# Other work lists for the sixteen slots of a state-space scan

## The chip, the cores and the metric

The kernel runs on one core of one Trainium2 chip. A core has a matrix engine (PE in the profile), a vector engine (DVE), a scalar engine for activation functions (ACT), a general engine (POOL) and a queue engine (SP) that here only starts transfers. Each engine works through its own list of instructions strictly in the order in which they are written; the engines meet only at semaphores. The metric is the device time of one execution in microseconds, taken as the median of several.

## The reference, cut to what matters

Four layers follow one another on 1024 tokens of 512 values: a state-space layer (a scan in chunks, as in Mamba-2), a linear layer with routed low-rank parts, an attention layer and a second linear layer; each is followed by a residual sum and a layer norm. Only the first is touched here. Cut to its core:

```
proj = einsum('bsd,ed->bse', x, in_proj_w)            # gate, hBC, dt
hBC  = silu(conv4(hBC) + conv_b)                      # hs, B, C
dt   = clip(softplus(dt + dt_bias), 0, 100)
A_cum = cumsum(dt * -exp(A_log), within a chunk of 128)
L    = exp(segsum(A_dt))
Y_diag = einsum('bzlhn,bzshn,bhzls,bzshp->bzlhp', C, B, L, hs * dt)
states = einsum('bzlhn,bhzl,bzlhp->bzhpn', B, exp(A_cum[-1] - A_cum), hs * dt)
Y_off  = einsum('bzlhn,bzhpn,bhzl->bzlhp', C, carried states, exp(A_cum))
g    = (Y_diag + Y_off + hs * D) * silu(gate)
out  = rmsnorm(g, in 8 groups) * norm_w
return einsum('bsi,oi->bso', out, out_proj_w)
```

There are 128 heads of 64 values in 8 groups, 2 sequences of 512 tokens, and 4 chunks of 128 tokens in each sequence.

## The kernel before, in words

The scan takes one group of 16 heads after the other, in two halves of 8 heads. For each half and each of the 8 token tiles there is one step, so a group has 16 steps. The first group is written out, the other seven are a hardware loop, and what is left over of the last group is written out behind it.

Every product that needs full precision is made of three matmuls on numbers split into a high and a low part (`split3`, lines 73 to 75). So each weight piece is loaded by a transfer (`load`), its high part is made on ACT and its low part on POOL, or on DVE for the pieces of the output weights (`split`). A group has 14 pieces; pieces 6, 7, 12 and 13 are output weights (`wo_h`, `wo_l`), piece 12 and 13 those of the second half.

One step s runs through these items, spread over the engines:

- `tile0`, `tile`: four products (two k each) that make one tile of `hs` in a bank `pj`; ACT moves it out (L638), DVE adds three shifted taps of the convolution (L707), ACT applies Silu (L642). `bc0`, `bc` and `bcsilu` do the same for B and C, four times in a group.
- `gate0`, `gate`: the gate's product; ACT applies Silu (`sgate`, L664).
- `hturn`: PE turns `hs` into the bank `tb`; DVE makes `xdt` (L733) and, where a state is needed, `xdec` (L737); ACT copies it to `hst` (L671); POOL makes the skip part `yb` (L791).
- `decay0`, `decay1`: POOL subtracts (`M`, L799, from the rows `srow` that a transfer brings), ACT applies Relu (`relu0`, `relu1`, L675) and Exp (L679), DVE multiplies by `cbm` (L743).
- `off`, `diag`, `state`: the products of the scan (L579, L588, L596), each followed by a DVE item (L748, L753, L758/L761); `carry` on POOL (L805). `bturn` and `cb` turn B and make the product of C and B, twice in a group.
- POOL adds the parts (`off`, L809) and multiplies by the gate (`gate`, L815; semaphore `gated`).
- `turn`: PE turns the result into `gb` (L602); ACT makes its high part `gh` (L683) and DVE its low part `gl` (L764); ACT also squares it (`square`, L690).
- `project0`, `project`: the output product in the bank `ob`. ACT copies it to `gacc` for the first half (L695), DVE adds it for the second (L768, L771).

The order of all this is written down in a table for each engine (`PE_SLOT`, `ACT_SLOT`, `DVE_SLOT`, `POOL_SLOT`, `SP_SLOT`). A slot is a stretch in which each engine runs through its table once; there are sixteen, numbered -6 to 9. An entry is an item and a lag: `("project", -2)` means that in slot s the item of step s - 2 is done. `SPLIT_SLOT` tells in which slot each of the 14 pieces is split and whether at the place `split0` or `split1`. `scan_order` turns the tables into the lists, with the steps of the next group or of the one before wrapped around. Each engine waits in `stages` for exactly the counts that its item needs.

Of PE's waits these matter here. `project0` of step i waits for the output weights, for `gl` of step i and for the bank `ob`:

```
lo_ready(pe, g, 7 if i < 8 else 13)
after(pe, gl_ready, g, STEPS, i)
after(pe, ob_read, g, STEPS, i - 1)
```

`turn` waits for `gated` of its step, `hturn` for the Silu of the last of four tiles and for `tb` to be free, `state` for `xdec` and for the bank `ya`, `cb` for `tb` behind `bturn`.

Of the kernel before, what the change touches and what calls it, by code (L numbers as in the profile page):

```python
# [79 lines left out]
def prologue(nc, K, D):  # L80


    with ExitStack() as st:
# [129 lines left out]
        def _(act):  # L213
# [3 lines left out]
            for k in range(KD):  # L217
# [25 lines left out]


FIRST_SLOT = -6
SPLIT_SLOT = [(-6, 0), (-6, 1), (-5, 1), (-3, 1), (-1, 0), (-1, 1), (1, 0), (1, 1), (2, 1), (4, 1), (7, 0), (7, 1), (9, 0), (9, 1)]
LOAD_SLOT = [-6, -6] + [slot for slot, _ in SPLIT_SLOT[:-2]]
BC_SLOT, TURN_SLOT, BEGIN_SLOT = [-4, -3, 0, 1], [-1, 3], [-6, 2]
AHEAD = NZ

PE_SLOT = [("tile0", 0), ("tile", 0), ("bturn", 0), ("off", 0), ("diag", 0), ("bc0", 0), ("bc", 0), ("project0", -1),
           ("project", -1), ("state", 0), ("gate0", 1), ("cb", 0), ("gate", 1), ("hturn", 1), ("turn", 0)]
ACT_SLOT = [("split0", 0), ("turn", -1), ("split1", 0), ("hturn", 0), ("gate", 0), ("relu0", 1), ("square", -1), ("tile", 0),
            ("relu1", 1), ("bturn", 0), ("bc", 0), ("decay0", 1), ("decay1", 1), ("silu", 0), ("project", -1), ("bcsilu", 0)]
DVE_SLOT = [("decay0", 0), ("state", -1), ("xdec", 0), ("hturn", 0), ("decay1", 0), ("split0", 0), ("project", -2), ("turn", -1),
            ("split1", 0), ("off", 0), ("diag", 0), ("tile", 0), ("bc", 0), ("cb", 0)]
POOL_SLOT = [("gate", -1), ("rms", -2), ("decay0", 1), ("decay1", 1), ("split0", 0), ("hturn", 0), ("split1", 0), ("carry", 0),
             ("off", 0)]
SP_SLOT = [("begin", 0), ("load", 0), ("rows", 2)]

SOME_STEPS = {"off": OFFS, "xdec": STATES, "state": STATES, "carry": CARRIES}
SLOT_TABLES = {"split": [slot for slot, _ in SPLIT_SLOT], "load": LOAD_SLOT, "bc": BC_SLOT, "bc0": BC_SLOT, "bcsilu": BC_SLOT,
               "bturn": TURN_SLOT, "cb": TURN_SLOT, "begin": BEGIN_SLOT}


def count_of(what):
    return len(SLOT_TABLES[what]) if what in SLOT_TABLES else STEPS


def scan_order(slot_items):  # L270

    order = []
    for slot in range(FIRST_SLOT, FIRST_SLOT + STEPS):
        for name, lag in slot_items:
            what = name[:5] if name in ("split0", "split1") else name
            if what in SLOT_TABLES:
                for n, at in enumerate(SLOT_TABLES[what]):
                    if (at - slot) % STEPS == 0 and (what == name or SPLIT_SLOT[n][1] == int(name[-1])):  # L280
                        order.append((what, n if at == slot else n - count_of(what)))
            else:
                s = slot + lag + (AHEAD if what in ("tile0", "tile", "silu") else 0)
                if s % STEPS in SOME_STEPS.get(what, range(STEPS)):
                    order.append((what, s))
    return order


PE_ORDER, ACT_ORDER, DVE_ORDER, POOL_ORDER, SP_ORDER = (scan_order(x) for x in (PE_SLOT, ACT_SLOT, DVE_SLOT, POOL_SLOT, SP_SLOT))
PROJ_USES = [x for x in PE_ORDER if x[0] in ("tile0", "bc0", "gate0")]  # L290
# [1534 lines left out]
```

## Time and profile before

| | |
|---|---|
| median of 3 runs | 2976.13 us (2974.08 to 2977.84) |
| the profiled execution's own time | 2968.85 us |
| its span | 2967.0 us |
| the scan in that span | from the first matmul at 96.67 us to the last at about 1754 us |
| PE busy, whole span | 2809.9 us (95%) |
| DVE, ACT, POOL busy | 1833.7, 1764.8, 1264.3 us (62%, 59%, 43%) |
| granted clock of PE | 0.983 on the mean |

A row of the timeline gives the start in microseconds from the span's start, the length, the engine, the line of the kernel and the tiles written and read; in brackets stands how long the engine sat idle before, and who ended that. Matmuls are pipelined, so a matmul's length overlaps with the next one: what one costs is the distance between two starts.

### The profile page before, as it was taken

The numbers are of one execution on the slowest core, as the hardware profiler recorded it, in microseconds if no ns is written. First come the engines' busy times: TensorE is split into PE (matmuls) and PEld (weight loads), VectorE is DVE, ScalarE is ACT, GpSimd is POOL, SyncE is SP. The second block draws the span as 40 slices with busy tenths as digits, with TensorE's granted clock in tenths as the row PEclk, the third lists the DMA queues.
The fourth block names the chain that finished last, engine by engine and source line by source line (L and its number), as shares of the span: only waits on it lengthen the run. The fifth ranks groups of instructions, "written<-read, shape, count | busy, mean of one in ns | idle before, by whom it ended". The sixth has DMA issues, their size and how long they took to land. (4 is left out here: it accounts for less than half of the span.)

```text
span 2967.0 us, 51120 instructions
## 1 busy us (share of the span) xinstructions
PE 2809.9 (95%) x16712; PEld 2234.2 (75%) x16712; DVE 1833.7 (62%) x3154; ACT 1764.8 (59%) x3137; POOL 1264.3 (43%) x1226
## 2 busy tenths in 40 slices
PE   3599999999999999999999977999999999999997
PEld 3477777777777777777777766888888888888875
DVE  4267767767667667577677655545555555555555
ACT  1387777777777777777877742434444434434433
POOL 0257666667576666666675653111020201111003
PEclk9799999999999999999999988999999999999999
DMA  2322222222221222222222111101010101001001
GB/s 71 109 74 89 74 86 75 74 75 78 90 69 71 74 89 74 89 72 74 82 86 74 58 47 36 36 29 36 21 50 14 50 14 43 29 28 37 20 15 47
DMA packets 65692, 175.20 MB, mean 59 GB/s; under 512 B 15536, under 2 KB 22064, under 8 KB 65456
## 3 DMA queue, kind: packets, MB, share of 16 engines
q1 hardware_dynamic: 65456, 172.32, 16.9%
q8 instruction: 116, 1.90, 0.3%
q14 instruction: 120, 0.98, 0.1%
HBM read 166.98 MB, written 5.31 MB: 58 GB/s over the span
## 5 line engine op out<-in xcount | busy, mean ns | idle before, releaser
L1510 ACT ACTIVATE probs<-a_s,nmax 128x128 f32<-128x128 f32 (+3 forms) x256 | 135.1, 528 | 383.6 <-DVE nmax L1545 383.4
L799 POOL TENSOR_TENSOR M<-srow,cf 128x512 f32<-128x512 f32 x256 | 280.1, 1114 | 102.5 <-DMA srow<-scratch_s_row 102.5
L707 DVE SCALAR_TENSOR_TENSOR hs<-pj,cw,hs 128x511 f32<-128x511 f32 (+2 forms) x384 | 286.0, 745 | 55.7 <-ACT hs L638 46.7
L791 POOL TENSOR_TENSOR yb<-hst,cf 128x512 f32<-128x512 f32 x128 | 142.1, 1110 | 291.1 <-ACT hst L671 269.8
L73 PE MATMUL pj<-xh,whs_h 128*128 128x512 f32 x512 | 213.4, 417 | 43.9 <-POOL whs_l L784 29.7
L73 PE MATMUL pj<-wg_h,xh 128*128 128x512 f32 x512 | 239.9, 469 | 1.4 <-POOL wg_l L784 1.4
L1380 POOL TENSOR_TENSOR awo_l<-araw,awo_h 128x1024 fp32r<-128x1024 f32 x16 | 39.9, 2491 | 468.5 <-ACT awo_h L1376 468.5
L743 DVE TENSOR_TENSOR M<-M,cbm 128x512 f32<-128x512 f32 x256 | 218.1, 852 | 22.4 <-issue 15.0
L73 PE MATMUL ob<-wo_h,gh 128*128 128x512 f32 x512 | 212.8, 416 | 17.6 <-DVE wo_l L715 8.7
L683 ACT ACTIVATE gh<-gb 128x512 fp32r<-128x512 f32 x128 | 76.3, 596 | 220.9 <-PE gb L602 220.8
L1551 DVE TENSOR_TENSOR pT_l<-a_t,pT_h 128x128 fp32r<-128x128 f32 (+3 forms) x256 | 124.3, 486 | 131.3 <-ACT pT_h L1517 131.3
L75 PE MATMUL pj<-xh,whs_l 128*128 128x512 f32 x512 | 202.9, 396 | 0.0
L74 PE MATMUL pj<-xl,whs_h 128*128 128x512 f32 x512 | 202.6, 396 | 0.0
L75 PE MATMUL ob<-wo_h,gl 128*128 128x512 f32 x512 | 202.2, 395 | 0.0
L74 PE MATMUL ob<-wo_l,gh 128*128 128x512 f32 x512 | 201.9, 394 | 0.0
L75 PE MATMUL pj<-wg_h,xl 128*128 128x512 f32 x512 | 200.9, 392 | 0.0
L74 PE MATMUL pj<-wg_l,xh 128*128 128x512 f32 x512 | 200.7, 392 | 0.0
L588 PEld LDWEIGHTS yd<-xdt,M 128*64 128x64 f32 x4096 | 130.1, 138 | 85.2 <-issue 84.2
L815 POOL TENSOR_TENSOR yb<-yb,sgate 128x512 f32<-128x512 f32 x128 | 169.4, 1323 | 48.1 <-DVE yb L753 35.4
L737 DVE TENSOR_TENSOR xdec<-tb,cf 128x512 f32<-128x512 f32 x96 | 66.2, 690 | 166.6 <-PE tb L573 166.6
L679 ACT ACT_TABLE_LOAD x128 | 164.2, 1283 | 2.3
L675 ACT ACTIVATE M<-M 128x512 f32<-128x512 f32 x256 | 162.6, 635 | 2.2 <-POOL M L799 2.2
(270 smaller groups left out, 8378.6 us busy)
## 6 DMA issues: line engine op xcount, KB each, us to landing
srow<-scratch_s_row SPq DMA_DIRECT2D x128, 512.0 KB, 4.8
raw<-in_scan_pieces SPq DMA_DIRECT2D x96, 512.0 KB, 3.3
araw<-in_attention_pieces SPq DMA_DIRECT2D x64, 512.0 KB, 3.2
raw<-in_bc_pieces SPq DMA_DIRECT2D x16, 256.0 KB, 2.6
scratch_coef<-coef SPq DMA_DIRECT2D x1, 2624.0 KB, 9.0
cf<-scratch_coef SPq DMA_DIRECT2D x16, 164.0 KB, 3.9
x_raw<-in_xT SPq DMA_DIRECT2D x1, 2048.0 KB, 8.1
acc<-in_x SPq DMA_DIRECT2D x1, 2048.0 KB, 14.0
```

What stands on the lines that cost most here:

```text
L73: pe.matmul(out, sh, mh, start=first and i == 0, stop=False)
L74: pe.matmul(out, sh, ml, start=False, stop=False)
L75: done = pe.matmul(out, sl, mh, start=False, stop=last and i == n - 1)
L588: done = pe.matmul(yd[rows, h * HP:(h + 1) * HP], M[(2 * i + a) % 4][:, j, rows], xdt[i % 2][:, h, :], start=True, stop=True)
L675: act.activation(flat(M[n % 4][:, :, :]), flat(M[n % 4][:, :, :]), ACT.Relu).then_inc(e_relu, 1)
L679: act.activation(flat(M[n % 4][:, :, :]), flat(M[n % 4][:, :, :]), ACT.Exp, scale=-1.0).then_inc(e_ready, 1)
L707: dve.scalar_tensor_tensor(out[:, shift:], bank[:, 0:SEQ - shift], w[:, 3 - shift:4 - shift], out[:, shift:], ALU.mult, ALU.add).then_inc( ...
L743: dve.tensor_tensor(M[n % 4][:, :, :], M[n % 4][:, :, :], cbm[:, b, i % NZ, :].unsqueeze(1).broadcast_to([P, 4, P]), ALU.mult).then_inc(m_ ...
L791: pool.tensor_tensor(yb[i % 4][:, :, :], hst[i % 2][:, :, :], coef(half, SKIP, 0), ALU.mult).then_inc(skip_ready, 1)
L799: pool.tensor_tensor(M[n % 4][:, :, :], srow[i % 2][:, 4 * a:4 * a + 4, :], cf[half][:, at:at + 4].unsqueeze(2).broadcast_to([P, 4, P]), A ...
L815: pool.tensor_tensor(flat(yb[i % 4][:, :, :]), flat(yb[i % 4][:, :, :]), sgate[i % 2][:, :], ALU.mult).then_inc(gated, 1)
L1510: act.activation(probs[i % NZ][:, :], sb_[i % 2][:, 0:width], ACT.Exp, bias=nmax[:, i:i + 1], accum_out=rsum[:, i:i + 1]).then_inc(s_read[ ...
```

## The change

Nothing is added or taken out; the same items stand at other places of the slot, and three of the fourteen pieces are split in another slot (piece 3 one slot earlier, pieces 8 and 9 one slot later; their transfers move with them, since `LOAD_SLOT` is made from `SPLIT_SLOT`).

```diff
-SPLIT_SLOT = [(-6, 0), (-6, 1), (-5, 1), (-3, 1), ..., (2, 1), (4, 1), (7, 0), (7, 1), (9, 0), (9, 1)]
+SPLIT_SLOT = [(-6, 0), (-6, 1), (-5, 1), (-4, 0), ..., (3, 1), (5, 1), (7, 0), (7, 1), (9, 0), (9, 1)]
```

The other tables, each in the order of the slot: on PE, `state` and `cb` now stand between the two halves of the output product, `bturn` behind `diag`, and `turn` ahead of `hturn`. On ACT, both splits stand ahead of `turn`, the copy of `ob` moves from the slot's end to the start of the next slot, `gate` stands ahead of `hturn`, `relu1` ahead of `tile`, and `square` (and `bc`) between `decay0` and `decay1`. On DVE, `decay0` and `state` move from the start of a slot to the end of the one before, `decay1` stands first, `split0` before `hturn`, `xdec` behind `xdt`, and `split1` ahead of `turn`. On POOL, `carry` stands ahead of `split1`.

ACT, at the seam of slots 8 and 9 in the loop, before: `wo_h` is the high part of pieces 12 and 13, `gh` the high part of the turned result, `hst` the copy of the turned `hs`.

```order
L679 ACTIVATE M<-M 128x512 x2
L642 ACT_TABLE_LOAD
L642 ACTIVATE hs<-hs 128x512
L695 ACTIVATE gacc<-ob 128x512
L47 ISA
L627 ACTIVATE wo_h<-raw,nw 128x512 x2
L683 ACTIVATE gh<-gb 128x512
L627 ACTIVATE wo_h<-raw,nw 128x512 x2
L47 REGISTER_ALU
L671 ACTIVATE hst<-tb 128x512
L664 ACTIVATE sgate<-pj 128x512
```

The same place now:

```order
L679 ACT_TABLE_LOAD
L679 ACTIVATE M<-M 128x512
L690 ACTIVATE yb,ssq<-yb 128x512
L679 ACTIVATE M<-M 128x512
L642 ACT_TABLE_LOAD
L642 ACTIVATE hs<-hs 128x512
L695 ACTIVATE gacc<-ob 128x512
L47 ISA
L627 ACTIVATE wo_h<-raw,nw 128x512 x4
L683 ACTIVATE gh<-gb 128x512
L664 ACTIVATE sgate<-pj 128x512
```

The two halves of `wo_h` moved together ahead of `gh`, `sgate` went ahead of `hst`, and the square `L690` came between the two Exp; there is still one table load ahead of the Exp and one ahead of the Silu.

DVE, slot 9 in the loop, before: `wo_l` is the low part of pieces 12 and 13.

```order
L758 COPY prev<-ya 128x512
L737 TENSOR_TENSOR xdec<-tb,cf 128x512
L733 TENSOR_TENSOR xdt<-tb,cf 128x512
L743 TENSOR_TENSOR M<-M,cbm 128x512
L47 REGISTER_ALU
L715 SCALAR_TENSOR_TENSOR wo_l<-raw,nw,wo_h 128x512 x2
L764 TENSOR_TENSOR gl<-gb,gh 128x512
L47 REGISTER_ALU
L715 SCALAR_TENSOR_TENSOR wo_l<-raw,nw,wo_h 128x512 x2
L748 TENSOR_TENSOR hst<-ya,cf 128x512
L753 TENSOR_TENSOR yb<-yd,yb 128x512
```

The same place now:

```order
L758 COPY prev<-ya 128x512
L743 TENSOR_TENSOR M<-M,cbm 128x512
L47 REGISTER_ALU
L715 SCALAR_TENSOR_TENSOR wo_l<-raw,nw,wo_h 128x512 x2
L733 TENSOR_TENSOR xdt<-tb,cf 128x512
L737 TENSOR_TENSOR xdec<-tb,cf 128x512
L47 REGISTER_ALU
L715 SCALAR_TENSOR_TENSOR wo_l<-raw,nw,wo_h 128x512 x2
L764 TENSOR_TENSOR gl<-gb,gh 128x512
L748 TENSOR_TENSOR hst<-ya,cf 128x512
L753 TENSOR_TENSOR yb<-yd,yb 128x512
```

The first `wo_l` moved ahead of the two items that need the turned `hs`, and `gl` moved behind the second `wo_l`.

## Rows read from the trace of the kernel before

**Rows 1.** The page's first part: engine, busy us, share, instructions.

```profile
PE 2809.9 (95%) x16712; PEld 2234.2 (75%) x16712; DVE 1833.7 (62%) x3154; ACT 1764.8 (59%) x3137; POOL 1264.3 (43%) x1226
```

**Rows 2.** Busy time by stage of the scan; after the engines, granted clock, transfers.

```profile
100.00:300.00 200.00, 186.18 (x1159) 144.47 (x1158) 126.02 (x179) 144.03 (x221) 110.00 (x97) 0.97 0.22 76
300.00:500.00 200.00, 198.33 (x1319) 154.33 (x1318) 142.41 (x200) 154.73 (x243) 131.07 (x126) 1.00 0.23 79
...
1700.00:1760.00 60.00, 43.92 (x295) 32.80 (x294) 35.68 (x54) 28.61 (x46) 35.36 (x64) 0.96 0.06 15
```

**Rows 3.** PE's waits in the scan: total us, times, longest.

```profile
PE ob L73 <- DVE wo_l L715: 8.7, 8, 1.2
PE ob L73 <- DVE gl L764: 5.1, 3, 1.7
...
PE pj L73 <- issue: 4.1, 6, 1.0
...
PE pj L73 <- ACT sgate L664: 0.7, 1, 0.7
PE tb L573 <- ACT hs L642: 0.5, 1, 0.5
```

**Rows 4.** Timeline of PE, ACT and DVE around slot 9 of one group.

```profile
656.81 1.15 PE L588 MATMUL yd<-xdt,M 128*64 128x64 f32 x32
659.04 0.51 PE L73 MATMUL ob<-wo_h,gh 128*128 128x512 f32 x1 [1.08 <-DVE wo_l L715]
...
650.61 0.63 ACT L642 ACTIVATE hs<-hs 128x512 f32<-128x512 f32 x1
651.15 0.58 ACT L695 ACTIVATE gacc<-ob 128x512 f32<-128x512 f32 x1
651.63 1.33 ACT L627 ACTIVATE wo_h<-raw,nw 128x512 fp32r<-128x512 f32 x2
653.31 0.60 ACT L683 ACTIVATE gh<-gb 128x512 fp32r<-128x512 f32 x1 [0.36 <-PE gb L602]
653.81 1.32 ACT L627 ACTIVATE wo_h<-raw,nw 128x512 fp32r<-128x512 f32 x2
...
654.68 1.41 DVE L715 SCALAR_TENSOR_TENSOR wo_l<-raw,nw,wo_h 128x512 fp32r<-128x512 f32 x2
...
656.61 2.38 DVE L715 SCALAR_TENSOR_TENSOR wo_l<-raw,nw,wo_h 128x512 fp32r<-128x512 f32 x2
```

**Rows 5.** Timeline, slot 8: POOL's rows arrive late; ACT behind it.

```profile
643.29 2.08 POOL L799 TENSOR_TENSOR M<-srow,cf 128x512 f32<-128x512 f32 x2 [2.99 <-DMA srow<-scratch_s_row]
...
646.22 0.62 ACT L675 ACTIVATE M<-M 128x512 f32<-128x512 f32 x1
```

**Rows 6.** ACT from 300 to 1700 us: total and mean, then idle before.

```profile
L679 ACT ACT_TABLE_LOAD x111 | 142.4, 1283 | 2.0
...
L683 ACT ACTIVATE gh<-gb 128x512 fp32r<-128x512 f32 x110 | 65.6, 596 | 177.8 <-PE gb L602 177.8
```

**Rows 7.** Timeline, an ordinary slot: its first matmul, DVE at `ya`, PE at `state`.

```profile
618.32 0.48 PE L73 MATMUL pj<-xh,whs_h 128*128 128x512 f32 x1
...
622.20 0.69 DVE L748 TENSOR_TENSOR hst<-ya,cf 128x512 f32<-128x512 f32 x1 [1.55 <-PE ya L579]
...
626.07 1.02 PE L596 MATMUL ya<-xdec,Btok 128*128 128x512 f32 x2
```

**Rows 8.** Timeline, slot 7, the densest on POOL.

```profile
638.68 1.62 POOL L815 TENSOR_TENSOR yb<-yb,sgate 128x512 f32<-128x512 f32 x1
...
640.95 0.60 PE L573 MATMUL tb<-ident,hs 128*128 128x128 f32 x4
```

**Rows 9.** Timeline, the first group (133 to 155 us) and behind the loop (1707 us on).

```profile
133.31 0.50 PE L73 MATMUL pj<-wg_h,xh 128*128 128x512 f32 x1 [1.44 <-POOL wg_l L784]
...
1708.87 0.68 DVE L764 TENSOR_TENSOR gl<-gb,gh 128x512 fp32r<-128x512 f32 x1
...
1741.22 1.28 ACT L664 ACT_TABLE_LOAD   x1
```

## What the lists do to the time: the prediction

> **What bounds the kernel now.** I began with the busy times of the page. PE is busy 95% of the whole span, the next engine 62% [rows 1]. An average hides the stages, so the second look was the same table by stage. In the middle of the scan PE is busy 198.33 of 200 us at full granted clock, ACT 154.73, DVE 142.41, POOL 131.07 [rows 2]. The reader is to see three things in these rows: the steady scan is bound by PE to within 1%; the ramp at its start leaves 13.8 us of 200 idle, the end behind the loop 16.1 of 60; and no other engine is close to its limit. The change moves items and neither adds nor removes one, so PE's work stays. What the lists can win is PE's idle time, and what they can lose is new idle time on PE. Everything else is bookkeeping on engines that have room.
>
> So the third view was the list of PE's waits within the scan [rows 3]. One wait comes back in every group: the output product waits for the low part of the output weights, 8.7 us in 8 waits, one a group. The 5.1 us behind `gl` are three waits behind the loop, where there are no tiles of a next group to fill in. The "issue" idle of up to 1.0 us at the first matmul of the loop body is the seam of the hardware loop; it stays, as the loop does. The rest are single waits of the first group.
>
> **The wait for the output weights, 8 times.** In the timeline of slot 9, PE's `diag` starts at 656.81 and the output product at 659.04 after 1.08 us of idle, so it would have started at 657.96 [rows 4]. It is released by the second `wo_l`, 656.61 + 2.38 = 658.99. The chain ahead of that: ACT finishes the Silu (650.61), copies `ob` (651.15), makes the first pair of `wo_h` (651.63), idles 0.36 us for PE's `gb`, makes `gh` (653.31), and only then the second pair of `wo_h`, done 655.13. On DVE the first `wo_l` stands behind three items that need the turned `hs`, and `gl` stands before the second.
>
> In the new order both pairs of `wo_h` stand ahead of `gh`. Two bounds for ACT's start of them. The early one is the present 651.63: a pair takes 651.63 to 652.96, the four together about 2.65, and `gh` would start at 654.28. The late one adds what slot 8 can lose: `relu1` now stands ahead of `tile` and needs the second `M` of POOL, which ends at 643.29 + 2.08 = 645.37 since its rows come late [rows 5]. Then `relu1` and `tile` end their turns by 646.6; table load 1.28, Exp, square, Exp (about 0.6 each), table load 1.28 give the Silu at about 651.0 and `wo_h` at about 652.05, 0.4 later than now, and `gh` at about 654.7.
>
> DVE then: first pair of `wo_l` as soon as the first pair of `wo_h` is there (653.0 or 653.4), 1.4 us; `xdt` and `xdec`, 0.6 each by their distance; second pair 1.4 us; `gl` 0.7 with what lies between. By the early bound the pair ends at about 657.1 and `gl` at 657.7, before 657.96: no wait. By the late bound they end at 657.5 and 658.15: a wait of about 0.2, counted with the 0.05 us of the semaphore. So the 1.08 us shrink to between 0 and 0.25, and what ends the wait is then `gl`, not `wo_l`. I take 0.15, nearer to the late bound because slot 8 does show the late rows: 8 x (1.08 - 0.15) = 7.4 us. The worst I can bound from rows is that ACT loses another whole `wo_h` pair (1.3 us), for instance because piece 13 is not yet loaded: then nothing is won, 0 us. The best is all of [rows 3]'s 8.7.
>
> **The single waits.** In the first group `cb` now stands ahead of the gate product. PE waits there 1.44 us for `wg_l` [rows 9] and 0.5 us for the Silu [rows 3]; `cb` (0.82 us from start to start) goes into the first wait, and `relu1` leaves the stretch between `tile` and the Silu on ACT, which is 0.5 us of work. I count 0.5. The wait for `sgate`, 0.7 us [rows 3], goes, since `sgate` no longer stands behind `hst`: 0.7. Behind the loop, the three waits for `gl`: now DVE does `xdec`, `xdt`, `M`, two items of the output and then `gl` at 1708.87 [rows 9]. `M` moves ahead (0.6 won), but `xdt` starts 0.35 later since `hturn` now stands behind `turn`: 0.25 each, 0.75 together. Against that, ACT there has to load the Silu table, 1.28 us, ahead of `sgate`, and that load now stands ahead of `hst` as well [rows 9]; only in the last step does it reach PE, by about 0.4. Net 0.35. Below nothing: if that table load reached PE in each of the four steps behind the loop it would cost 4 x 0.4 = 1.6 and make this part -0.8.
>
> **The moved items that I cost at nothing.** All rest on cover that could fail.
> `turn` ahead of `hturn`: `gb` comes 0.44 us earlier, `tb` 0.35 later. ACT waits for `gb` in nearly each slot, 177.8 us over 110 items, 1.6 each [rows 6], so ACT has room ahead of `gh` for the split (1.05 us) and the copy of `ob` (0.5) that now stand there. `hst` and what POOL makes of it come about 0.35 later, covered by the 1.55 us that DVE waits for `off` in an ordinary slot [rows 7]. PE's `turn` needs POOL's `gated`: in slot 7 it ends at 638.68 + 1.62 = 640.30, PE's turning starts at 640.95 [rows 8], now with `turn` first; that is the smallest margin found, 0.65 us instead of 1.1, and no loss.
> `state` inside the output product: it starts 626.07 - 618.32 = 7.75 us into the slot [rows 7], now six matmuls of 0.23 earlier, at 6.35. The item that frees `ya` ends at 622.20 + 0.69, 4.6 into the slot [rows 7], and `xdec` before that. The matmuls of `state` stay.
> `bturn` behind `diag`, `cb` behind half of the output product: ACT's copy lies between them; by the same distances it ends about 0.6 us before `cb` would start.
> Pieces 8 and 9 a slot later: POOL has them ready more than 4 us before their first product for piece 9, and before the end of its slot for piece 8. Piece 9's transfer order makes `srow` late in slot 6 by 0.8 us, which ACT's queue absorbs.
> The loop's seam: DVE's first item behind it is `M`, not two items; nothing on PE depends on it.
>
> **A rule against this change.** ACT's list now puts `square` and, in four slots, an Identity between the two Exp. The table loads take 1283 ns each, and 111 of them stand ahead of an Exp in 1400 us, one a slot [rows 6], and as many ahead of a Silu. The lists shown with the change have the same two loads. The Trainium skill (ScalarE: Activation LUTs, Rules for kernel authors) says to group by table set and to finish one set before switching; its section Table sets adds that cheap functions are part of every set. By the first sentence alone each slot would pay for two more switches, by the second for none; the lists agree with the second, so nothing is added to the sum.
>
> **The sum.** 7.4 + 0.5 + 0.7 + 0.35 = 8.95, say 9.0 us less. The profiled execution took 2968.85 us (1.85 outside its span of 2967.0), so 2959.9. The median of the runs is 7.3 us above that execution; the same distance gives 2967.1, which I round to 2967.5.
>
> **The rivals.**
> (1) The wait only changes its owner. For it: three items of ACT and DVE now stand ahead of `gl`, and my late bound has `gl` as the last. If ACT or DVE is another 0.8 us late, the output product waits 1.0 for `gl` where it waited 1.08 for `wo_l`. Against it: the bounds above. Gain 1 to 3 us, time about 2974: no change that can be told.
> (2) Slower. `hturn` now queues behind `turn` on PE, so a late `gated` holds both and the next tile. The place is slots 7, -1, 5 and -5, where POOL makes a weight's low part (2.4 us) ahead of the sum and the gate. It decides where POOL's gate ends more than 0.65 us later than now in slot 7 [rows 8], or more than about 1.3 in slot 5, to which piece 9 has moved. If each is passed by another 0.5 us, this costs 4 x 0.5 x 8 = 16 us; with 7.4 won back at slot 9, 2976 + 16 - 9 = 2983. For it: ACT makes two splits ahead of `gh`, `sgate` and `hst` in slots 7 and -1, about 1.0 later for `gh`, 0.6 for `hst`. Against it: POOL is then still busy with the first low part, so `hst` is not what it waits for.
> (3) More table loads, by the rule above taken alone: two of 1.28 us in each of 128 slots. ACT would go from 155 to about 196 of 200 us and Silu would come after `hturn` needs it, 1.5 us or more in four slots a group: 48 us, about 3015. Against it speak the lists.
>
> **How the numbers follow.** A measurement of this kernel can tell about 0.2%, 6 us, from no change. Forecast (4 to 12 us won) 0.62; rival 1 (no more than 4 us either way) 0.27; rival 2 0.10; rival 3 0.01. The edge at 6 us cuts the lower end off the forecast, 0.03, and rival 1 is all within: faster 0.59, same 0.30, slower 0.11. The range goes from 2960, all of the group waits and the single waits gone and a run scatter of 2 us, to 2978, where rival 1 with scatter lies; the forecast's own range is 2963 to 2972.
>
> **What would show it.** In the profile after: PE's wait behind `wo_l` gone from the list, one of 0 to 0.3 us behind `gl` in slot 9 in its place; PE's busy time unchanged, 2810 us; as many table loads as before; ACT's wait for `gb` down from 1.6 a slot. A new line in PE's waits for `yb` L815 or `hst`, eight times or more, would be rival 2; a wait of 1 us for `gl` in each group rival 1. I am wrong if PE's idle in 200 us of the steady scan is not about 0.7 to 1 us instead of the 1.7 now [rows 2].

## The result, and the profile after

The changed kernel takes 2959.33 us (median of 5 runs, 2957.80 to 2961.55), the kernel before 2976.13 on the same chip (5 runs, 2973.66 to 2977.84). The ratio is 0.9944, 95% interval 0.9933 to 0.9955. It is faster by about 17 us where 8.6 were forecast, and 2959.33 lies just under the range that began at 2960. (One run of an experiment below, 3207 us at a granted clock of 0.84, was disturbed and is left out of its ratio.) The profiled execution of the changed kernel took 2959.57 us with a span of 2957.8; the sum of the steps alone had been 2959.9. So the sum came out and the time did not, and both halves of that sentence need an explanation.

The first part of the page after, to set beside [rows 1]:

```profile
PE 2807.2 (95%) x16712; PEld 2235.5 (76%) x16712; DVE 1880.9 (64%) x3154; ACT 1776.7 (60%) x3137; POOL 1301.8 (44%) x1226
```

Counts are the same. PE's busy time is the same to 0.1%. DVE is busy 47 us longer and POOL 38 us longer with the same number of instructions. That fits with more of their instructions lying side by side (the rows on `wo_l` below show what that does to one kind), but no run isolates it. Neither engine is close to its limit.

Busy time by stage, after, to set beside [rows 2]: window, its length, then PE, PE's weight loads, DVE, ACT, POOL, then granted clock, share and rate of the transfers.

```profile
100.00:300.00 200.00, 188.65 (x1163) 146.75 (x1162) 128.29 (x179) 145.22 (x221) 113.09 (x98) 0.95 0.26 86
300.00:500.00 200.00, 199.26 (x1327) 155.62 (x1326) 149.75 (x201) 156.62 (x242) 136.03 (x126) 1.00 0.23 77
500.00:700.00 200.00, 199.54 (x1330) 155.95 (x1329) 148.10 (x200) 157.89 (x244) 134.98 (x126) 1.00 0.24 79
...
1100.00:1300.00 200.00, 197.86 (x1323) 154.60 (x1322) 148.90 (x199) 155.90 (x242) 134.37 (x125) 1.00 0.23 74
```

PE's idle time in 200 us was 1.7 before. It is 0.5 and 0.7 in two of these windows and 2.1 in another: the gain is not the same in each group. Over 300 to 1700 us the mean is 1.25, not the 0.7 to 1 that I had named as the test. PE's waits in the scan, after (total us, times, longest), to set beside [rows 3]:

```profile
PE pj L73 <- issue: 4.7, 6, 1.1
PE ob L73 <- DVE gl L764: 4.3, 3, 1.4
PE ob L73 <- issue: 4.0, 4, 2.2
...
PE gb L602 <- POOL yb L815: 2.1, 1, 2.1
PE ob L73 <- DVE wo_l L715: 1.7, 2, 1.0
```

The wait for `wo_l` fell from 8.7 us in eight waits to 1.7 in two. Two more waits of slot 9 stand under "issue" for `ob` (0.58 and 0.45 us), a name without an owner, so the list alone makes the wait look smaller than it is. The wait for `sgate` is not in the list, and the three waits for `gl` behind the loop became a little shorter. The seam of the loop (issue for `pj`) stayed. The wait of `turn` for POOL's `gated` in the last step grew: it was 0.90 us before.

The wait in slot 9 can be read more exactly from the distance between the first matmul of `diag` and the first of the output product: 1.08 us without a wait, as in the group around 656 us of the changed kernel.

```profile
655.16 1.15 PE L588 MATMUL yd<-xdt,M 128*64 128x64 f32 x32
656.24 0.50 PE L73 MATMUL ob<-wo_h,gh 128*128 128x512 f32 x1
```

What such a distance has above 1.08 us, in the eight groups in turn:

| kernel | slot 9, eight groups | the four behind the loop |
|---|---|---|
| before | 1.15 in five, 1.16, 1.16, 1.24 | 1.87, 1.87, 1.87, 1.68 |
| after | 0 in four; 0.75, 0.66, 1.11, 0.53 | 1.51, 1.51, 1.50, 0.90 |

Slot 9 gives back 9.3 - 3.05 = 6.2 us. The timeline of a group of the changed kernel that still waits, around 856 us (POOL, ACT, DVE, PE), answers [rows 4, 5]:

```profile
843.38 2.04 POOL L799 TENSOR_TENSOR M<-srow,cf 128x512 f32<-128x512 f32 x2 [3.71 <-DMA srow<-scratch_s_row]
...
845.45 0.63 ACT L675 ACTIVATE M<-M 128x512 f32<-128x512 f32 x1 [0.37 <-POOL M L799]
...
851.14 0.63 ACT L642 ACTIVATE hs<-hs 128x512 f32<-128x512 f32 x1
851.68 0.58 ACT L695 ACTIVATE gacc<-ob 128x512 f32<-128x512 f32 x1
852.16 2.55 ACT L627 ACTIVATE wo_h<-raw,nw 128x512 fp32r<-128x512 f32 x4
854.61 0.58 ACT L683 ACTIVATE gh<-gb 128x512 fp32r<-128x512 f32 x1
...
853.52 1.41 DVE L715 SCALAR_TENSOR_TENSOR wo_l<-raw,nw,wo_h 128x512 fp32r<-128x512 f32 x2 [1.93 <-ACT wo_h L627]
854.85 0.68 DVE L733 TENSOR_TENSOR xdt<-tb,cf 128x512 f32<-128x512 f32 x1
855.45 0.68 DVE L737 TENSOR_TENSOR xdec<-tb,cf 128x512 f32<-128x512 f32 x1
856.05 1.40 DVE L715 SCALAR_TENSOR_TENSOR wo_l<-raw,nw,wo_h 128x512 fp32r<-128x512 f32 x2
857.37 0.68 DVE L764 TENSOR_TENSOR gl<-gb,gh 128x512 fp32r<-128x512 f32 x1
...
858.15 0.47 PE L73 MATMUL ob<-wo_h,gh 128*128 128x512 f32 x1 [0.68 <-DVE wo_l L715]
```

This is the chain of the "late bound", item for item: rows late on POOL, ACT's Relu behind them, Silu, the copy, four `wo_h`, `gh`; then on DVE a pair of `wo_l`, `xdt`, `xdec`, the second pair, `gl`. The page names `wo_l`, which was done at 857.45; `gl` was done at 858.05 and PE starts 0.1 later. So `gl` ends the wait, as expected, though the row says otherwise: two semaphores, and the wrong one named.

How late the rows are decides which groups wait. In the slot ahead of slot 9, POOL waited for them 3.71, 3.61, 4.07 and 3.48 us in the four groups in which PE waits, and 1.61 to 1.79 us in the four in which it does not. This lateness differs between executions too. Two runs below leave ACT's, DVE's and SP's lists as in the changed kernel (e5, e9); PE waits 0.77 us in one group of the first and in none of the second, where POOL waited 1.42 to 2.76 us. So the 3.05 us are those of one execution.

### The profile page after: what moved, and what is told of

Read it like the earlier page. It is cut to its first block and busy times, and to the rows that moved or that the text cites. A ratio compares the mean times of both kernels' runs of the same rounds, so it can differ in the third digit from the quotient of the medians.

```text
span 2957.8 us, 51106 instructions
## 1 busy us (share of the span) xinstructions
PE 2807.2 (95%) x16712; PEld 2235.5 (76%) x16712; DVE 1880.9 (64%) x3154; ACT 1776.7 (60%) x3137; POOL 1301.8 (44%) x1226
## 5 line engine op out<-in xcount | busy, mean ns | idle before, releaser
L799 POOL TENSOR_TENSOR M<-srow,cf 128x512 f32<-128x512 f32 x256 | 297.9, 1184 | 87.8 <-DMA srow<-scratch_s_row 87.1
L791 POOL TENSOR_TENSOR yb<-hst,cf 128x512 f32<-128x512 f32 x128 | 154.6, 1207 | 270.8 <-ACT hst L671 247.9
L743 DVE TENSOR_TENSOR M<-M,cbm 128x512 f32<-128x512 f32 x256 | 258.6, 1020 | 9.4 <-issue 6.2
L73 PE MATMUL ob<-wo_h,gh 128*128 128x512 f32 x512 | 251.6, 491 | 10.0 <-DVE gl L764 4.3
L733 DVE TENSOR_TENSOR xdt<-tb,cf 128x512 f32<-128x512 f32 x128 | 88.4, 691 | 197.1 <-issue 143.4
L73 PE MATMUL pj<-wg_h,xh 128*128 128x512 f32 x512 | 200.0, 391 | 0.0
```

Source lines behind the costliest of these rows:

```text
L73: pe.matmul(out, sh, mh, start=first and i == 0, stop=False)
L743: dve.tensor_tensor(M[n % 4][:, :, :], M[n % 4][:, :, :], cbm[:, b, i % NZ, :].unsqueeze(1).broadcast_to([P, 4, P]), ALU.mult).then_inc(m_ ...
L791: pool.tensor_tensor(yb[i % 4][:, :, :], hst[i % 2][:, :, :], coef(half, SKIP, 0), ALU.mult).then_inc(skip_ready, 1)
L799: pool.tensor_tensor(M[n % 4][:, :, :], srow[i % 2][:, 4 * a:4 * a + 4, :], cf[half][:, at:at + 4].unsqueeze(2).broadcast_to([P, 4, P]), A ...
```

## The experiments

All were timed in five rounds beside the kernel before on the same chip. Medians of different chips are compared only through that kernel, which took 2973.7, 2974.0 and 2975.2 there (65 runs).

**The kernel before, once more** (e1). No edit.

> The kernel before, unchanged, profiled and timed once more. The first profiled execution took 2968.85 us, 7.3 us less than the median of its timed runs, while that of the kernel with the new lists (2959.57) agrees with its median. Theory A (the profiled execution of before was a lucky one, and executions of this order of work scatter between about 2969 and 2978): the new profile has another own time, about 2974 to 2977, and in it the idle time of PE in the scan is up to 8 us longer than in the first trace, at waits that can be named. Theory B (profiling itself changes the time of this order): the profiled execution is again near 2969 and the timed runs near 2976.

2974.08 against 2973.68, ratio 1.0007 [0.9997, 1.0017]. The trace matters more than the time. Slot 9 again waits 1.15 us a group, but from the first tile matmul to the scan's last addition it takes 1662.3 us where the first trace had 1659.6, and the layers behind take 1213.7 where the first trace had 1210.8. The execution from which I had made the sum (2968.85) was faster than all 65 others (lowest 2969.03). No wait accounts for it; stretches of lower granted clock do for most of it. In the scan, one such stretch lies behind the loop (1733.2 to 1736.6 us, clock 0.50): the step around it takes 12.8 us where the first trace had 11.3. The other place is the last layer. Below is the same stretch, 110 to 50 us ahead of the end, in four traces; the clock is the third number from the end, a mean over time at 2.4 GHz (1.0) and at 1.2 GHz (0.5). In this run:

```profile
2862.40:2922.40 60.00, 49.56 (x238) 39.70 (x238) 26.68 (x66) 16.54 (x45) 0.00 (x0) 0.89 0.05 18
```

In the first trace of before:

```profile
2857.00:2917.00 60.00, 49.11 (x251) 39.59 (x250) 28.50 (x72) 18.04 (x49) 0.00 (x0) 0.97 0.05 18
```

In the changed kernel:

```profile
2847.80:2907.80 60.00, 49.06 (x251) 39.53 (x250) 28.46 (x72) 18.07 (x49) 0.00 (x0) 0.97 0.06 18
```

In the run with the rows first (e7, below):

```profile
2848.20:2908.20 60.00, 49.59 (x235) 39.72 (x234) 25.28 (x62) 16.52 (x45) 0.00 (x0) 0.86 0.05 18
```

PE is busy as long in each, but at a clock of 0.97 it gets through 251 matmuls and at 0.89 or 0.86 through 235 to 238. None of the kernels differs there in a single instruction. Both traces that the prediction and its result rest on happened to be of the good kind.

**One list at a time** (e2, e3, e4). The kernel before with: PE's list alone; ACT's and DVE's lists; POOL's list and the splits.

```diff
-PE_SLOT = [("tile0", 0), ("tile", 0), ("bturn", 0), ("off", 0), ("diag", 0), ..., ("hturn", 1), ("turn", 0)]
+PE_SLOT = [("tile0", 0), ("tile", 0), ("off", 0), ("diag", 0), ..., ("turn", 0), ("hturn", 1)]
```

> Only PE's list is the new one; ACT, DVE, POOL and the splits stay as before. By the theory of the prediction PE's list wins nothing by itself: the wait for the output weights in slot 9 stays at 1.08 us, turn is 0.44 us earlier and state 1.4 us earlier, both under cover: 2976 within 2 us. Rival (PE's list is where the unexplained 8 us come from): 2968 or less.

> Only ACT's and DVE's lists are the new ones. By the theory of the prediction nearly the whole gain is here, since the wait for the output weights (8.7 us in 8 waits) goes by these two lists alone: 7 to 9 us less than before if the rest of the gain comes from elsewhere (2967 to 2969), and the whole 16 to 17 us less (2959 to 2960) if the unexplained part also lies with these two engines.

> Only POOL's list and the three slots of SPLIT_SLOT (pieces 3, 8 and 9, with their transfers) are the new ones. By the theory of the prediction this wins nothing: 2976 within 2 us, and the wait for the output weights is still there 8 times. Rival (the unexplained 8 us come from the transfers: with pieces 8 and 9 in slots 2 and 4 the rows for POOL come late, and the timed runs pay for it): about 2968.

| kernel | median | before there | ratio |
|---|---|---|---|
| PE's list | 2981.87 | 2973.68 | 1.0019 [1.0010, 1.0029] |
| ACT's and DVE's | 2963.65 | 2973.68 | 0.9962 [0.9949, 0.9976] |
| POOL's and the splits | 2974.87 | 2973.68 | 0.9999 [0.9990, 1.0008] |

PE's waits with its new list and the old ones elsewhere:

```profile
PE ob L73 <- DVE wo_l L715: 12.2, 8, 1.5
PE ob L73 <- DVE gl L764: 6.9, 4, 1.7
```

The wait for `wo_l` did not shrink, it grew to 1.59 us a group: PE comes earlier and DVE comes when it came before. In seven groups a slot of 12.5 us became 13.0 as well. Alone, PE's list is a loss, where I had expected no change. ACT's and DVE's lists alone already bring 10 us, about two thirds of the whole; slot 9 then waits 0.68 us in the first group and in no other. POOL's list and the shifted pieces do nothing that can be told from the scatter.

**State inside or behind the output product** (e5, e6). The changed kernel with `state` put back behind, and the kernel before with only `state` put inside.

```diff
-            ("state", 0), ("project", -1), ("gate0", 1), ("gate", 1), ("turn", 0), ("hturn", 1)]
+            ("project", -1), ("state", 0), ("gate0", 1), ("gate", 1), ("turn", 0), ("hturn", 1)]
```

```diff
-            ("project", -1), ("state", 0), ("gate0", 1), ("cb", 0), ("gate", 1), ("hturn", 1), ("turn", 0)]
+            ("state", 0), ("project", -1), ("gate0", 1), ("cb", 0), ("gate", 1), ("hturn", 1), ("turn", 0)]
```

> The new lists, but on PE the product `state` stands behind the whole output product again. Theory S (matmuls of `state` are 0.045 us cheaper where they stand between the two halves of the output product, seen in 12 of 16 slots of each trace that has PE's new list): an ordinary slot goes from 12.11 to 12.15 us and the whole kernel gets 12 x 8 x 0.045 = 4.3 us slower than the new lists, about 2963.5. Rival (the place of `state` is free; the shorter slots come from turn ahead of hturn or from the scatter of executions): slots stay at 12.11 and the time at 2959 to 2960.

> The kernel before with one edit: `state` stands between the two halves of the output product. Theory S: 0.045 us less in 96 slots, but the output weights in slot 9 come as late as before while PE is there a little earlier, so 8 waits grow by up to 0.1 to 0.4 each: 1 to 4 us less than before, and an ordinary slot at 12.11 to 12.12 us. Rival (free): the time of before within 1 us and slots of 12.15.

The first: 2961.50, ratio 0.9960 [0.9946, 0.9973]. The second: 2969.88 against 2973.99, ratio 0.9986 [0.9977, 0.9995], a gain of 4.1 us from one swap that removes no wait. The wait for `wo_l` stays, at 1.15 us. What changes is the length of a slot with a state. An ordinary one in the kernel before with `state` inside (PE):

```profile
618.58 0.48 PE L73 MATMUL pj<-xh,whs_h 128*128 128x512 f32 x1
...
624.93 1.02 PE L596 MATMUL ya<-xdec,Btok 128*128 128x512 f32 x2
625.39 0.79 PE L73 MATMUL ob<-wo_h,gh 128*128 128x512 f32 x1
...
627.17 0.39 PE L73 MATMUL pj<-wg_h,xh 128*128 128x512 f32 x1
...
630.68 0.48 PE L73 MATMUL pj<-xh,whs_h 128*128 128x512 f32 x1
```

From tile to tile 12.10. Over some thirty such slots the mean distances between starts are:

```
                          slot    state + next   11 gate matmuls   output matmuls
before                   12.165       1.086          0.231             0.232
before, again            12.165       1.087          0.231             0.232
before, state inside     12.115       1.091          0.227             0.231
after                    12.113       1.092          0.227             0.231
after, state behind      12.168       1.086          0.231             0.232
```

The `state` item costs the same in both places. What differs most are the gate's matmuls: each takes 0.231 us when they follow `state`, and 0.227 when they follow the output product. By the unrounded distances these eleven give 0.035 of the 0.05 us. Another 0.02 lies in the output product (before, one distance of 0.241 stands at its middle), and `state` takes 0.005 back. The three other kinds of slot with a state, 45 in all, get only 0.034 shorter. Over the 96 slots with a state this makes 4.2 us. Why the matmuls follow more slowly the runs don't show. The 15 slots with `bturn` and `cb` go from 12.51 to 12.49 us in each trace with PE's new list, another 0.4 us in all.

**Rows first** (e7). The changed kernel, with SP bringing the rows `srow` ahead of the next pieces.

```diff
-SP_SLOT = [("begin", 0), ("load", 0), ("rows", 2)]
+SP_SLOT = [("begin", 0), ("rows", 2), ("load", 0)]
```

> The new lists, but on SP the rows' transfer stands ahead of the loads of weight pieces in each slot. Theory R (what is left of the wait in slot 9, 3.05 us over four of eight groups, is there because the rows for POOL come late in slot 8, behind two weight pieces of the same queue, so that the second Relu, the tile, the Silu, `wo_h`, `wo_l` and `gl` are all late by the same amount): the wait in slot 9 goes in all groups and the time falls by about 3 us, to about 2956.5. Rival (it is ACT's own work that is too long there): the wait stays, 2959 to 2960. If the weight pieces are now late instead, slower by 1 us or more, with waits for `wg_l` or `whs_l` on PE.

2958.07, ratio 0.9946 [0.9933, 0.9960]. The extra distance in slot 9 is 0 in all eight groups. SP's queue in the changed kernel at the group of the timeline above:

```profile
833.20 3.73 SPq L504 DMA_DIRECT2D raw<-in_scan_pieces  x2
837.18 8.74 SPq L509 DMA_DIRECT2D srow<-scratch_s_row  x3
```

And with the rows first:

```profile
834.13 5.43 SPq L509 DMA_DIRECT2D srow<-scratch_s_row  x2
...
836.57 2.49 POOL L799 TENSOR_TENSOR M<-srow,cf 128x512 f32<-128x512 f32 x2
```

POOL no longer waits for the rows ahead of slot 9 in any group. That the late rows make the late chain late rests on the eight groups of one trace, in which PE waits exactly where POOL waited 3.48 us or more, and this run agrees. By itself the run proves less than it seems to: e9, below, keeps the old order on SP and has no wait in slot 9 either, because there the rows happened to come earlier. The groups of the loop take 201.4 us here and in e9 and 202.0 in the trace of the changed kernel. In the time the 3 us can't be told from the scatter.

**Both splits first, in the kernel before** (e8). Is it enough to bring the splits forward?

```diff
-ACT_SLOT = [("split0", 0), ("turn", -1), ("split1", 0), ("hturn", 0), ...
+ACT_SLOT = [("split0", 0), ("split1", 0), ("turn", -1), ("hturn", 0), ...
-DVE_SLOT = [..., ("split0", 0), ("project", -2), ("turn", -1), ("split1", 0), ...
+DVE_SLOT = [..., ("split0", 0), ("project", -2), ("split1", 0), ("turn", -1), ...
```

> The kernel before with one edit on ACT and one on DVE: `split1` stands ahead of `turn`. This is the smallest change that lets the second half of the output weights be ready early in slot 9. By the theory of the prediction it wins the greater part of the 9.3 us of waits: in slot 9 the last `wo_l` ends at about 657.5 instead of 658.99 and `gl` at 658.2 against 657.96, so about 0.3 us of wait is left in each group: 6 to 7 us less than before, about 2967.5. Rival (the wait only changes its owner, `gl`, and is 1 us long): within 2 us of before.

2979.43, ratio 1.0018 [1.0009, 1.0027]: slower, where I had expected 6 to 7 us less. The wait in slot 9 grew to 1.80 us in six groups (1.02 in two). DVE and POOL there:

```profile
860.97 4.31 DVE L715 SCALAR_TENSOR_TENSOR wo_l<-raw,nw,wo_h 128x512 fp32r<-128x512 f32 x4
865.20 0.68 DVE L764 TENSOR_TENSOR gl<-gb,gh 128x512 fp32r<-128x512 f32 x1
...
861.32 1.30 POOL L791 TENSOR_TENSOR yb<-hst,cf 128x512 f32<-128x512 f32 x1 [4.67 <-ACT hst L671]
863.31 1.42 POOL L805 TENSOR_TENSOR prev<-prev,cf 128x512 f32<-128x512 f32 x1 [0.70 <-PE ya L579]
```

Without DVE's other moves the first `wo_l` still stands behind `xdec`, `xdt` and `M`. (The prediction says that all three need the turned `hs`; `M` needs ACT's Exp.) All four then come in one piece and meet POOL's two multiplies: 4.31 us instead of two pairs at 1.4. `gl` is done at 865.88, and PE starts 0.1 later: the wait has gone over to `gl` and become longer, which was the rival of this run. One `wo_l` took 736 ns at least and 1534 at most in the changed kernel:

```profile
L715 DVE SCALAR_TENSOR_TENSOR wo_l<-raw,nw,wo_h x56: 736/746/1534, 351.3 to 1665.3; 128x512 fp32r<-128x512 f32 x56
```

The long ones lie beside a POOL instruction, as the 2.38 us pair of [rows 4] does. The Trainium skill (SBUF — State Buffer, section "SBUF: two separate sides") says that a DVE operation with two operands in SBUF and a GpSimd operation that reads SBUF exclude each other for a whole instruction; 746 against 1534 ns fits with that.

**ACT's list, DVE's list** (e10, e11), each alone in the kernel before (the lines of ACT and of DVE in the change).

> Only ACT's list is the new one. Theory C (what counts in slot 9 is where DVE's second `wo_l` and `gl` end, and DVE's old order puts both behind xdec, xdt, M and the first pair of `wo_l`, where POOL's multiply makes a pair 2.4 us long and not 1.4): the wait in slot 9 stays between 0.5 and 1.2 us in each group, so at most 4 us less than before, 2970 to 2975. Rival (ACT's order is the cause of the gain): 2967 or less.

> Only DVE's list is the new one. ACT still makes the second pair of `wo_h` behind `gh`, done at about 655.1 in slot 9, so `wo_l` can be ready at about 656.6 if POOL does not slow it; `gl` is behind it at 657.3, ahead of 657.96. By theory C the wait in slot 9 goes (8 to 9 us less than before, 2965) and the waits behind the loop shrink from 1.87 to 1.5. Rival (both lists are needed): a wait of 0.5 us or more is left in each group, 2969 or more.

ACT's: 2977.13, ratio 1.0008 [0.9999, 1.0016], slot 9 waits 0.97 to 1.45, a little above what I had expected. DVE's: 2965.13, ratio 0.9966 [0.9954, 0.9978], slot 9 waits 0.25 in six groups, 0.06 and 0.58 in the others. DVE's list is the change, as far as waits go; with ACT's list beside it the 0.25 goes too (e3). Behind the loop it does this (DVE):

```profile
1701.16 0.69 DVE L733 TENSOR_TENSOR xdt<-tb,cf 128x512 f32<-128x512 f32 x1 [1.55 <-issue]
1701.77 0.68 DVE L737 TENSOR_TENSOR xdec<-tb,cf 128x512 f32<-128x512 f32 x1
1702.37 0.68 DVE L768 TENSOR_TENSOR gacc<-ob,gacc 128x512 f32<-128x512 f32 x1
1703.08 0.75 DVE L771 SCALAR_TENSOR_TENSOR acc<-gacc,rms,acc 128x512 f32<-128x512 f32 x1
1703.75 0.68 DVE L764 TENSOR_TENSOR gl<-gb,gh 128x512 fp32r<-128x512 f32 x1
```

`M` no longer stands among the items between `xdt` and `gl`. The four waits there are 1.51, 1.16, 1.16 and 0.56 us.

**hturn ahead of turn** (e9). The changed kernel with PE's last two items swapped back.

```diff
-            ("state", 0), ("project", -1), ("gate0", 1), ("gate", 1), ("turn", 0), ("hturn", 1)]
+            ("state", 0), ("project", -1), ("gate0", 1), ("gate", 1), ("hturn", 1), ("turn", 0)]
```

> The new lists, but on PE `hturn` stands ahead of `turn` again. Theory D (turn first gives `gh`, and with it `gl`, an earlier start): behind the loop, where each of four steps waits 1.50, 1.50, 1.50 and 0.90 us for `gl`, the waits grow by 0.1 to 0.4 each, and the last `gl` of slot 9 stays as late as now: 0.5 to 1.5 us slower than the new lists, about 2960.5. Rival (DVE's list alone shortens these waits, since `xdt` comes later with turn first and that costs as much as `gh` wins): no change, 2959 to 2960, and the waits behind the loop at 1.5 or less.

2958.36, ratio 0.9949 [0.9937, 0.9961]. I had expected it to be slower; it can't be told from the changed kernel. Slot 9 has no wait in that trace. The waits for `gl` behind the loop are 1.50, 1.16, 1.16 and 0.56: with `hturn` first, `xdt` comes 0.35 us earlier, and in three of the four steps so does `gl`. But other waits take that back. PE's waits behind the loop in this run:

```profile
PE gb L602 <- POOL yb L815: 2.9, 1, 2.9
...
PE ya L596 <- DVE hst L748: 0.8, 2, 0.4
```

All of PE's idle time there, up to the last `turn`, is 8.3 us, against 8.1 in the changed kernel. Neither order of `turn` and `hturn` shows a gain over the other.

**turn ahead of the output product on DVE** (e12). The version that the runs point to: rows first, and `gl` ahead of the two additions.

```diff
-DVE_SLOT = [..., ("xdec", 0), ("project", -2), ("split1", 0), ("turn", -1), ("off", 0),
+DVE_SLOT = [..., ("xdec", 0), ("split1", 0), ("turn", -1), ("project", -2), ("off", 0),
-SP_SLOT = [("begin", 0), ("load", 0), ("rows", 2)]
+SP_SLOT = [("begin", 0), ("rows", 2), ("load", 0)]
```

> The new lists with the rows' transfer first, and on DVE `split1` and `turn` ahead of the two items of the output. Theory D: behind the loop each step waits for `gl`, which stands behind two output items of 0.7 and 1.04 us; now only the first output item, which PE's next product needs as well, is left behind it, so three waits of 1.5 shrink to about 0.5 and the time falls by about 3 us against the same kernel without this edit (2958.07): 2955. Rival (in slots with a split DVE now idles for `gh` with the output items behind it, and PE waits for `ob`): no change or slower, with new waits for `ob`'s reader (L768) on PE.

2956.69 (2955.72 to 2959.73), ratio 0.9941 [0.9928, 0.9954]. Behind the loop the output product waits 0.76, 0.76, 0.76 and 0.16 us, where I had expected 0.5. The first three waits are now for `ob`'s reader (L768), the owner that the rival named, and two of 0.76 us ahead of `state` and 2.8 instead of 2.1 for `gated` are new, so PE's idle time there falls from 8.1 us only to 7.4. It has the lowest median of all, but its interval overlaps with that of the changed kernel. In the traces the scan takes 1644.9 us instead of 1649.15, but with the rows first alone (e7) it takes 1645.75, and in e9 1645.8: this edit is worth less than a microsecond there.

## Why the prediction was right in sign and wrong in size

The steps, beside what the traces show (after against the second trace of before; us):

| step | forecast | measured |
|---|---|---|
| slot 9, eight waits | 7.4 | 6.2 |
| single waits of the first group | 1.2 | 1.3 |
| behind the loop | 0.35 | 0.7 |
| state inside the output product | 0 | 4.2 |
| `bturn` and `cb` in their new places | 0 | 0.4 |
| sum | 9.0 | 12.8 |

The single waits are the sums of PE's waits for `wg_l`, the Silu and `sgate` in the first group: 0.3 + 1.5 + 0.7 = 2.5 in the second trace of before (1.4 + 0.5 + 0.7 in the first), and 0.8 + 0.4 = 1.2 after, where `bturn` waits 0.8 for ACT instead. The whole scan, from first tile matmul to last addition, went from 1662.3 to 1649.15 us, 13.2; the terms add up to 12.8. The seams of the loop scatter (4.1, 4.5 and 4.7 us in the three traces), and so do the stretches of low clock behind the loop (one of them costs the second trace of before 1.5 us, another the changed kernel 0.9).

**Slot 9: right in mechanism, chain and owner, a little too high in size.** I took the wait that stays as 0.15 in each group. It is either 0 or 0.53 to 1.11, 0.38 on the mean of this execution, and less in those of e5 and e9. The bound "between 0 and 0.25" was too narrow above: I had rows that show late `srow` in one group and put one lateness into the chain. How late they are differs from group to group and from execution to execution. The profile had a sign of it, the 2.99 us for which POOL waited for them [rows 5]; that this wait has a spread is what I should have read in several groups.

**Behind the loop: the mechanism was right, the size too small.** I set 0.75 for the three waits and took off 0.4 for a table load of ACT that would reach PE in the last step [rows 9]. The three waits gave 0.36, 0.36 and 0.37, which is 1.1. Without `turn` first they gave 0.71 in two of them (e9), not the 0.6 that I had set for `M`, and the later `xdt` takes the 0.35 back. In the last step the wait for `gl` became 0.78 shorter, but the step did not. Its `diag` and the last `turn`, before:

```profile
1740.87 1.15 PE L588 MATMUL yd<-xdt,M 128*64 128x64 f32 x32
...
1747.56 0.66 PE L602 MATMUL gb<-ident,yb 128*128 128x128 f32 x4 [0.90 <-POOL yb L815]
```

After:

```profile
1731.31 1.15 PE L588 MATMUL yd<-xdt,M 128*64 128x64 f32 x32
...
1738.38 0.66 PE L602 MATMUL gb<-ident,yb 128*128 128x128 f32 x4 [2.06 <-POOL yb L815]
```

From the one to the other 6.69 us, and now 7.07: the table load stands ahead of `hst`, `hst` and POOL's chain behind it come later, and the last `turn` waits for them. That is the 0.4 of the forecast. The part won 1.1 - 0.4 = 0.7.

**The moved items costed at nothing: one of them was not nothing.** "The matmuls of `state` stay" is the step that failed, 4.2 us. It is right of the `state` matmuls and wrong of the ones behind them. The rows of before held the difference: the distance of two matmuls in the kernel before is 0.227 in a tile and 0.231 in the gate product. I read rows [rows 7] for waits and took a matmul's distance for a constant. With some 4400 matmuls of this shape in the loop, 0.004 us each is worth as much as most waits. The other items costed at nothing cost nothing that shows, as e4, e9 and the unchanged slots without a state (11.27 us) say; `bturn` and `cb` even won 0.4 us.

**From the sum to the median: the step that failed by the largest amount.** I added 7.3 us because the median of before lay so far above its profiled execution. The median of after lies 0.2 below its own. The 7.3 was no property of the kernel: that execution was at the lowest end of all runs of before. A part of its luck was the clock in the last layer (3 us between 1210.8 and 1213.7), a part lay in the scan (1659.6 and 1662.3). So the sum 2959.9 agreed with 2959.57 by luck, two errors that cancel: the change won about 4 us more than the sum, and it was taken off an execution that was 5 to 7 us too fast. Taken off the median of before, the measured 12.8 gives 2963.3, so of the 17 us between the medians of the first chip about 4 stay without an owner that is shown. The late rows are a candidate: they cost the profiled execution of the changed kernel 3 us in slot 9, and those of e5 and e9 0.8 and 0. Whether its timed runs resemble the one or the others no trace shows. And on the other chips before's medians are 1 to 2.5 us lower.

**The rivals.** (1), the same wait under another owner, holds in three of eight groups of this execution (0.66, 0.75, 1.11 us), so its chance was not too high, but it needed to hold in all. (2) did not come: slot 7 [rows 8] has no wait for `gated` in any group of the loop, and PE's list of waits has a single one for it in the whole scan, the 2.1 us in the last step; POOL's list is neutral (e4). It was the wrong place to look for a loss, but losses of that size exist: e2 and e8 are each a part of the change and each slower than before, because DVE's list did not move with them. (3), more table loads, did not come either. ACT from 300 to 1700 us, after, to set beside [rows 6]:

```profile
L679 ACT ACT_TABLE_LOAD x111 | 142.4, 1283 | 2.0
...
L683 ACT ACTIVATE gh<-gb 128x512 fp32r<-128x512 f32 x111 | 65.9, 593 | 120.0 <-PE gb L602 119.9
```

Still one load a slot ahead of an Exp, with a square between the two. By the Trainium skill's "Table sets" (ScalarE: Activation LUTs), cheap functions such as relu, copy, identity and abs are in every set. This trace agrees, and shows the same of the square. ACT's wait for `gb` fell from 1.6 to 1.1 us a slot, as foreseen.

## What to carry to other kernels

When items move in an engine's list, look at the distance between starts of the instructions behind each moved item, not only at waits: in a loop of thousands of matmuls two hundredths of a matmul's length can be worth as much as a wait in each group. Lists of several engines are one edit: PE's new list alone lost 0.2%, and only beside the new lists of ACT and DVE did the whole come out ahead. Where a wait became shorter, follow the same step to its end: in the last step here another wait took all of it back. And count a wait in more than one execution before calling it gone. Take a forecast off the median, with the profiled execution used for differences only; the distance between the two is scatter of one run and does not carry over to the next kernel.

## What the hardware did that I had not expected

- Matmuls of the same shape follow each other at 0.227 us on the mean in one place and 0.231 in another, steadily over thirty slots and in each trace of the same order; in the gate product directly behind two `state` matmuls, or in the output product, it is 0.231. What makes the difference is open.
- The same 60 us of the last layer are granted a clock of 0.97 in three traces and of 0.86 to 0.91 in the others; the layers behind the scan then take 1209.6 to 1210.8 us or 1212.2 to 1215.8. The instructions there are the same in all of them. What decides between the two is open.
- One `wo_l` on DVE takes 746 ns alone and up to 1534 beside a POOL multiply, a pair 1.4 or 2.38 us, four in a row 4.31 us.
- The transfer of a row `srow` that POOL needs ahead of slot 9 took 4.0 us to land in a group where PE did not wait and 6.1 us in the group at 856 us; both were issued 19.1 us ahead of the first matmul of slot 9's `diag`.
